# Token mixing and routing, then an expert layer: two stages one after the other, or interleaved in one schedule

### What is the reference?

```python
# per token x (256 values), cut from the reference
n  = layernorm(x)
delta = softplus(n @ W1.T + b1)                 # 256 outputs
Bm, Cm = n @ W2.T + b2, n @ W3.T + b3           # 16 outputs each
x  = x + n * delta * sum(Bm * Cm)               # einsums of the reference, written out
n2 = layernorm(x)
probs = softmax(n2 @ router)                    # 8 experts
weights, indices = top_k(probs, 2)
weights = softmax(weights)
# for the two chosen experts e, weighted and summed:
y_e = (silu(n2 @ gating[e]) * (n2 @ up[e])) @ down[e]     # 256 -> 512 -> 256
out = x + sum(weights[e] * y_e)
```

### What does the change do?

Columns now go through stage 1 in 32 pairs. A first part, the fill (8 slots), has only stage-1 work, with the weights of one expert loaded and split in each slot. Then come 29 slots in which each engine alternates four expert tiles with one pair of columns, the last three of them with the end of the last pairs; then the last 19 tiles alone. As counts grow, VectorE writes a small table of four full tiles for each slot, and one table of 19 for the end. The low part of the down weights is not kept in SBUF: it is written to device memory in the fill, and each tile loads its 512 KB again. The gate and up banks of PSUM exist once, not twice. The mixing product uses the weights as float32 in one matmul where three with high and low parts were used. ScalarE switches its function table twice in a slot. All loops are unrolled. The two copies in `keep` become one. The gate and up low parts are computed by GpSimd, not VectorE.

```diff
-G = 4
-GROUPS = COLS // G
+G = 2
+PAIRS = COLS // G
...
+TURNS = 4
+FROM = 6
+SLOTS = PAIRS + 3
+SLOT_TILES = TURNS * (SLOTS - FROM)
+REST = TILES - SLOT_TILES
...
+    down_low = nc.dram_tensor("down_low", (E, P, DN), f32, kind="Internal").ap()
...
+        gate, up, hbank, xbank2, ybank2, routing = (
+            ctx.enter_context(nc.psum_tensor(name, [P, 512], f32))[:]
+            for name in ("gate", "up", "hbank", "xbank", "ybank", "routing"))
+        xbank, ybank = xbank2[:, 0:D], ybank2[:, 0:D]
...
+                def load_tile(k):
+                    eng.wait_ge(tabled, table_slot(k))
+                    row = eng.value_load(table[0:1, 1, k:k + 1], min_val=0, max_val=DUMMY)
+                    need(eng, tx_done, k - 1)
+                    need(eng, ids_kept, k - 1)
+                    if k < SLOT_TILES and k % TURNS == 0:
+                        pairs = FROM + k // TURNS - 4
+                        eng.wait_ge(*landed(pairs - 1))
+                        eng.wait_ge(*landed(pairs))
+                    elif k == SLOT_TILES:
+                        eng.wait_ge(*landed(PAIRS - 2))
+                        eng.wait_ge(*landed(PAIRS - 1))
+                        eng.wait_ge(padded, 16 * E)
+                def load_low(k):
+                    eng.wait_ge(tabled, table_slot(k))
+                    e = eng.value_load(table[0:1, 0, k:k + 1], min_val=0, max_val=E - 1)
+                    need(eng, down_done, k - 1)
+                    eng.dma_start(dlo[:, k % 2].bitcast(f32),
+                                  down_low[bass.ds(e, 1)].rearrange("a p n -> p (a n)"))\
+                        .then_inc(dlo_in[k % 2], 16)
...
+                def keep(k):
+                    wait_apart(*loaded(k))
+                    if k >= 8:
+                        wait_apart(*added_at(k - 8))
+                    eng.tensor_copy(idw[:, k % 8], xg[:, k % 2, ID:ROW].bitcast(i32)).then_inc(ids_kept, 1)
+                def add(k):
+                    eng.wait_ge(y_ready, k + 1)
+                    if k >= 1:
+                        wait_apart(*added_at(k - 1))
+                    else:
+                        wait_apart(dummies, 32)
+                    eng.indirect_dma_start(out, bass.IndirectOffsetOnAxis(idw[:, k % 8, 0:1].bitcast(u32), 0),
+                                           yt[:, k % 2], None, compute_op=ALU.add).then_inc(added[k % 2], 16)
...
+                def slot(s, i, t):
+                    measures, enters, first, second, third = stages(s)
+                    if 1 <= t <= TILES:
+                        high_h(t - 1)
+                    if 2 <= t:
+                        if t == 2 or (t - 2) % TURNS == 0:
+                            eng.wait_ge(tabled, table_slot(t - 2))
+                        scale_y(t - 2)
+                    if t + 2 < TILES:
+                        high_x(t + 2)
+                    if i == 0 and (first or second or third):
+                        A.preload_act_table_set("natural_log_exp_and_others")
+                        if merged(s):
+                            eng.wait_ge(stats1, s + 2)
+                            eng.wait_ge(stats2, s)
+                            own.mark(A.activation(ln[:], mv[:, :, :, 1], ACT.Ln, bias=EPS))
+                            own.wait()
+                            A.activation(y0[:], ln[:], ACT.Exp, scale=-0.5).then_inc(rs12, 1)
+                        elif second:
+                            eng.wait_ge(stats2, s)
+                            rsqrt(1, rs2)
+                        if third:
+                            exp_logits(s)
+                        if first:
+                            made = softplus_1(s)
+                            made = softplus_2(made)
+                        if third:
+                            exp_gap(s)
+                        if first:
+                            softplus_3(made)
+                        A.preload_act_table_set("silu_and_others")
+                    if i == 1 and second:
+                        norm_x2(s)
+                    if i == 2:
+                        if enters:
+                            norm_x(s)
+                        if second:
+                            copy_xt2(s)
+                    if i == 3 and enters:
+                        copy_xt1(s)
...
+                def plan(k, n, up):
+                    last = n == REST
...
+                def tables(s):
+                    if s + 2 in range(FROM, SLOTS):
+                        plan(TURNS * (s + 2 - FROM), TURNS, 0)
+                    elif s == SLOTS - 2:
+                        plan(SLOT_TILES, REST, P - 1)
...
-                    def product(c):
-                        if c % 2 == 0:
-                            eng.wait_ge(lo1, 2 * g + c // 2 + 1)
-                        zc = psum[c][:, 0:NZ]
-                        T.matmul(zc, ones_row[:], bz[:], start=True, stop=False)
-                        for k in range(DC):
-                            T.matmul(zc, xt_hi[:, c, k], wz[:, 0, k], start=False, stop=False)
-                            T.matmul(zc, xt_hi[:, c, k], wz[:, 1, k], start=False, stop=False)
-                            last = T.matmul(zc, xt_lo[:, c, k], wz[:, 0, k], start=False, stop=k == DC - 1)
-                        if c % 2 == 1:
+                def products(s):
+                    eng.wait_ge(xt1_done, s + 1)
+                    need(eng, z_free, s)
+                    for c in range(G):
+                        zc = z[:, c, 0:NZ]
+                        T.matmul(zc, ones_row[:], bz[:], start=True, stop=False, skip_group_check=True)
+                        for k in range(DC):
+                            last = T.matmul(zc, xt[:, c, k], wz[:, k], start=False, stop=k == DC - 1,
+                                            skip_group_check=True)
+                    last.then_inc(z_done, 1)
...
+                def down(k, e):
+                    hi = down_hi[:, bass.ds(e, 1), :].rearrange("p a n -> p (a n)")
+                    lo = dlo[:, k % 2]
+                    eng.wait_ge(hl_done, k + 1)
+                    need(eng, y_ready, k)
+                    for c in range(FC):
+                        w = slice(c * D, (c + 1) * D)
+                        T.matmul(ybank, ht[:, 0, c], hi[:, w], start=c == 0, stop=False, skip_group_check=True)
+                        T.matmul(ybank, ht[:, 1, c], hi[:, w], start=False, stop=False, skip_group_check=True)
+                    eng.wait_ge(dlo_in[k % 2], 16 * (k // 2 + 1))
+                    for c in range(FC):
+                        w = slice(c * D, (c + 1) * D)
+                        last = T.matmul(ybank, ht[:, 0, c], lo[:, w], start=False, stop=c == FC - 1,
+                                        skip_group_check=True)
...
+                for s in range(-2, FROM):
+                    measures, enters, first, second, third = stages(s)
+                    if first:
+                        products(s)
+                    if third:
+                        ranking(s)
+                    if second:
+                        second_transposes(s)
+                        logit(s)
+                    if enters:
+                        first_transposes(s)
+                experts = {}
+                transpose_x(0)
+                transpose_x(1)
+                experts[0] = expert_of(0)
+                eng.wait_ge(gu_lo, 2 * E)
+                eng.wait_ge(gu_hi, 2 * E)
+                eng.wait_ge(dn_hi, E)
+                eng.wait_ge(xt1_done, FROM + 1)
+                eng.wait_ge(xt2_done, FROM - 1)
+                gate_up(0, experts[0])
+                for t in range(TILES + 2):
+                    s, i = FROM + t // TURNS, t % TURNS
+                    measures, enters, first, second, third = stages(s)
+                    if t + 1 < TILES:
+                        experts[t + 1] = expert_of(t + 1)
+                    if 1 <= t <= TILES:
+                        transpose_h(t - 1)
+                    if t >= 2:
+                        down(t - 2, experts[t - 2])
+                    if t + 2 < TILES:
+                        transpose_x(t + 2)
+                    if i == 0 and first:
+                        products(s)
+                    if i == 1 and third:
+                        ranking(s)
+                    if i == 2 and second:
+                        second_transposes(s)
+                    if i == 3:
+                        if second:
+                            logit(s)
+                        if enters:
+                            first_transposes(s)
+                    if t + 1 < TILES:
+                        gate_up(t + 1, experts[t + 1])
```

More of the change, by code:

```diff
@@ L61, in moe_program @@
     ident = place("ident", [P, P], f32)
[L62 to L97, removed]
+    upper = place("upper", [P, P], bf16)
+    ones = place("ones", [P, P], bf16)
+    table = place("table", [1, 2, TILES + 1], i32)
+    gate_up_hi = place("gate_up_hi", [P, E, GU], f32r)
+    start = at[0]
```

(258 more changed lines are left out.)

1198 lines of the change are left out of this document (516 added, 682 removed).

### What does the profiler show before the change?

How to read it: one execution, slowest core, us unless ns; L and a number is a source line. 1 busy time by engine, 2 the same in 40 slices (tenths; PEclk the granted TensorE clock), 3 DMA queues, 4 the chain that set the end, 5 groups by cost and what they waited for, 6 DMA issues and landing times.

```text
span 996.5 us, 22013 instructions
## 1 busy us (share of the span) xinstructions
PE 862.1 (87%) x5142; PEld 774.1 (78%) x5143; DVE 461.8 (46%) x1418; ACT 457.1 (46%) x945; POOL 430.1 (43%) x582
## 2 busy tenths in 40 slices
PE   3768677776841899999999999999999999999994
PEld 3667567666741788888888888888888888888884
DVE  3777777687745233333333333333333333333331
ACT  4576756757543233434443344443343444334442
POOL 1166565655656134433334443333443333434333
PEclk9676757667665799999999999999999999999998
DMA  3255444543237133333333333333333333333332
GB/s 107 96 173 182 155 161 155 197 150 134 103 107 231 40 60 54 54 55 58 54 58 54 54 54 57 55 57 56 54 54 55 58 54 59 54 53 54 57 56 27
DMA packets 55459, 84.77 MB, mean 85 GB/s; under 512 B 7681, under 2 KB 43522, under 8 KB 55170
## 3 DMA queue, kind: packets, MB, share of 16 engines
q0 software_dynamic: 25584, 35.08, 20.7%
q1 hardware_dynamic: 29842, 49.35, 16.3%
HBM read 39.59 MB, written 44.80 MB: 85 GB/s over the span
## 4 chain that ended last, share of the span: by engine, by line
PE 65%; DMA 1%; issue 0%; POOL 0%; ACT 0%; SPq 0%; DVE 0%; ACTq 0%; POOLq 0%
PE z L1015 12%; PE z L1013 12%; PE z L1014 12%; PE bank L1034 6%; PE bank L1033 6%; PE bank L1035 6%; PE bank L1025 6%; PE bank L995 3%; DMA out<-y,row_ids 1%; DMA xg<-sorted_rows 0%; POOL out L916 0%; ACT y L954 0%; SPq L894 0%; DVE xg_t L967 0%; ACT xg_t L933 0%
## 5 line engine op out<-in xcount | busy, mean ns | idle before, releaser
L916 POOL DMA_INDIRECT out<-y,row_ids x135 | 209.9, 1555 | 407.6 <-ACT y L954 360.3
L1013 PE MATMUL z<-gate_up_hi,xg_t 128*128 x540 | 223.2, 413 | 0.3 <-issue 0.3
L977 DVE TENSOR_TENSOR h<-h,z 128x512 f32<-128x512 f32 x135 | 92.8, 688 | 272.3 <-ACT h L942 267.3
L1015 PE MATMUL z<-gate_up_hi,xg_t 128*128 x540 | 212.6, 394 | 0.0
L1014 PE MATMUL z<-gate_up_lo,xg_t 128*128 x540 | 212.2, 393 | 0.0
L942 ACT ACTIVATE h<-z 128x512 f32<-128x512 f32 x135 | 80.7, 598 | 247.0 <-PE bank L1025 244.2
L369 POOL DMA_INDIRECT sorted_rows<-rows,pos x128 | 131.9, 1031 | 80.3 <-issue 42.4
L1033 PE MATMUL bank<-down_hi,ht 128*128 x540 | 163.1, 302 | 1.6 <-DVE ht L980 1.6
L1034 PE MATMUL bank<-down_lo,ht 128*128 x540 | 152.2, 282 | 0.0
L1035 PE MATMUL bank<-down_hi,ht 128*128 x540 | 152.0, 282 | 0.0
L980 DVE TENSOR_TENSOR ht<-bank,ht 128x512 fp32r<-128x512 f32 x135 | 93.4, 691 | 99.5 <-ACT ht L946 99.5
(11 more groups left out here) (126 smaller groups left out, 1340.6 us busy)
## 6 DMA issues: line engine op xcount, KB each, us to landing
xg<-sorted_rows SPq DMA_DIRECT2D x135, 132.5 KB, 2.1
x<-x_in SPq DMA_DIRECT2D x16, 512.0 KB, 4.0
out<-x SPq DMA_DIRECT2D x16, 512.0 KB, 3.3
gate_up_raw<-gate_up_in SPq DMA_DIRECT2D x12, 512.0 KB, 5.3
down_raw<-down_in SPq DMA_DIRECT2D x12, 256.0 KB, 5.7
out<-y,row_ids POOLq DMA_INDIRECT x135, 3.8
sorted_rows<-rows,pos POOLq DMA_INDIRECT x128
gate_up_raw<-gate_up_in SPq DMA_DIRECT2D x2, 1024.0 KB, 6.8
```

The lines of the kernel that those rows point to most:

```text
L916: eng.indirect_dma_start(out, bass.IndirectOffsetOnAxis(row_ids[:, (u - 2) % 8:(u - 2) % 8 + 1].bitcast(u32), 0), y[:, u % 2], None, compu ...
L1013: T.matmul(bank, xg_t[:, u % 2, 0, c], hi[:, w], start=c == 0, stop=False)
L1015: last = T.matmul(bank, xg_t[:, u % 2, 1, c], hi[:, w], start=False, stop=c == DC - 1)
```

### How fast was the old version?

| | before |
|---|---|
| median of three runs | 996.77 us (995.26 to 996.8) |
| the profiled execution | 998.45 us, its span 996.5 us |
| TensorE busy (matmul) | 862.1 us, 87% of the span |
| VectorE, ScalarE, GpSimd busy | 461.8, 457.1, 430.1 us |
| mean DMA rate over the span | 85 GB/s |
| TensorE's share of the chain that ended last | 65% |

### Faster or slower?

The kernel now needs 5.5% less time.

The changed kernel takes 942.13 us (938.51 to 943.18, median of four runs), the kernel before 996.06 us beside it: a ratio of 0.9452, 95% interval 0.9425 to 0.948, so 54 us faster.

A forecast was written before the change was run, and what follows sets the result against it. TensorE was taken to bound the tiles, stage 1's chain of steps the fill. Fill 112 + 20, pairs 130, tiles 650 and tail 11 us made 923 us; 10 us for contention and stalls gave 933 us, range 885 to 985 us.

The forecast's parts named there:

- The main cause, that stage 1's waits are hidden behind tiles: In the slots mixing pairs and tiles: stage 1's waits vanish behind tiles, and only its TensorE work stays on the path.
- A pair beside tiles at 5 us of TensorE time, 130 us for 26: Stage 1 beside tiles: 4.1 us of full-clock TensorE work plus 1 us, put at 5 us a pair, 130 us for 26.
- 1 us for a float32 product: Stage 1's mixing product in plain float32, which had no profile row: put at 1 us more a pair.
- The fill at eight slots of 14 us and 20 us around them, 132 us: Stage 1 alone at the start: eight one-pair slots of 14 us, 112 us, plus 20 us to start and turn over.
- Contention between the reload of down weights and the chain of adds, 10 us for it and small stalls: In the tiles: loading 512 KB of low parts each makes output adds land later; 10 us for this and small stalls.
- The feared case, adds of 7 us that set the pace of every tile: In the tiles: shared DMA queues make each add 7 us, 1075 us in all; any slower result had chance 0.10.
- The tiles at 650 us and the tail at 11 us: Expert tiles and the kernel's end: 135 tiles at 4.8 us of TensorE each, 650 us, then a tail of 11 us.

### Why was the prediction right, and which of its terms were off?

The prediction was 933 us, faster, with a range of 885 to 985 us; measured were 942.13 us.

**The main cause, that stage 1's waits are hidden behind tiles: right.** The kernel is faster because 26 of 32 pairs of columns run beside expert tiles, where a pair costs little more than its work on TensorE. Without tiles beside them a pair waits on its own chain. Six pairs moved back out from beside tiles made the kernel 67.7 us slower (1009.78 us, already above the 996.6 us of the kernel before), eleven pairs 121.6 us (1063.68 us): 11 us for each pair, on one line. In the traces of these kernels a pair alone takes 15.3 to 15.7 us and a pair beside tiles 4.0 to 4.5 us. Nor did tiles get faster: one takes 4.82 us after and 4.84 us before. The price of a pair alone hangs on the order of its steps: with VectorE's measure of the next columns moved to the end of a fill slot, six pairs moved out cost 45.8 us (987.53 beside 941.69 us), 7.6 us each. Carried on to all 26 pairs, an estimate, the new form with no pair beside tiles would take 942 + 26 x 11.2 = 1233 us, or 942 + 26 x 7.6 = 1140 us in the other order, both far more than the old; so the gain is in the interleaving. The old stage 1 took 17.0 us from one group of four columns to the next (VectorE's gates at 142.54 and 159.58 us), 8.5 us a pair, and at its end TensorE waited 16.7 us for the first tile's rows, where the changed kernel waits 7.9 us. That the new form is dearer alone because slots of two columns pay the same chain for half the work is likely but not shown: the parts of the change (the float32 product, one set of banks, GpSimd's subtractions) were not run one by one.

**A pair beside tiles at 5 us of TensorE time, 130 us for 26: the path right, the sum partly by luck.** The price came from TensorE's busy time in stage 1, taken from clock 0.65 to full clock, and 1 us for a float32 product that no row showed. The stretch from the first tile's gate product to the last up product grew by 128.6 us. Of that the pairs' work beside tiles is about 117 us, 4.5 us a pair, from the time of the slots less four tiles each. The other 11 us are the start of the tiles and the seam to the last table, where the issues of eight pad copies held the tiles' loads back, TensorE waited 4.8 us and then ran at half clock for some matmuls. The float32 products fit within the 4.5 us: four matmul records take 0.97 us for a column at full clock, 0.49 us a product of 288 columns.

```profile
167.76 0.97 PE z L1063 x4
...
896.41 0.23 PE gate L1129
```

The Trainium skill, in "FP8 and Floating Point Precision", section "TensorE Precision Notes", says that true FP32 takes four passes through the array; the trace agrees, with 0.49 us beside 0.23 us for the 512-column product of split weights, 3.8 times per column.

**The fill at eight slots of 14 us and 20 us around them, 132 us: mis-sized.** The first tile's gate product starts at 139.7 us, 7.7 us later. Two things were not seen. The first matmul comes only at 31.6 us: all 8 MB of gate and up weights are issued at once, and the first down weights behind them take 18.96 us to land. With the loads spread out the first mixing product starts 11.6 us sooner, the first tile at 131.5 us, and the kernel takes 935.69 us. And a fill slot is not a sum of TensorE's and ScalarE's steps. From one pair's first transposes to the next it is 13.4 us at first and 17.4 to 18.0 us at the end, 16.0 us in the mean of six. The late ones are a loop of 17.3 us: scatters, their landing (3.8 us), rows that reuse the scattered buffer, a load of x that waits for them (2.7 us), VectorE's steps queued behind that load, scatters again. With the measure of x moved behind those steps the kernel took 941.69 us, no less: VectorE's gate then ran at the same time as GpSimd's subtraction of weights and took 2.98 us instead of 0.89 us.

**Contention between the reload of down weights and the chain of adds, 10 us for it and small stalls: right in kind.** The DMA share in the tiles rose from 0.34 to 0.70, but an add's median landing went only from 3.8 to 4.0 us (the longest took 7.2 us), and leaving 70 MB of reloads out gained 5.4 us (936.74 us). The feared case, adds of 7 us that set the pace of every tile, did not come. The cost of the reload did not come through the adds: in the profiles it is 2.4 us over 25 slots, where TensorE waits longer for the SiLU, and 3.4 us at the seam, where with the reload TensorE's clock falls behind the two waits for rows and in the one profile without it stays up. Why the clock falls in one and not in the other is open.

**The tiles at 650 us and the tail at 11 us: 10 us too short together.** The kernel before ran its first gate product at 328.3 us, not 335 us, so the tiles and what follows took 668 us of its span, and the tail grew by 3 us. Against the span of 939.5 us the fill was put 8 us too short and tiles and tail 10 us too short, while the pairs and the 10 us for stalls together were 11 us too long. That the sum came within 10 us of the measured time is in part these errors cancelling.

### What carries over to other kernels?

Where one stage is bound by its own chain of waits and the next by one engine, running them in one schedule costs little more than the first stage's work on that engine, and the seams: price it by that engine's busy time at the clock of the second stage, not by the first stage's length. What stays outside, here the fill, must be priced as a loop from buffer to buffer, with every DMA landing in it, and not by adding up engine steps. Before a wait is taken away, look at what another engine does during it: here GpSimd's work had been using VectorE's wait.

### What did the runs show of the hardware?

VectorE's scalar-tensor-tensor on 128 x 256 float32 elements takes 0.48 us, and 2.57 us at the longest when it meets one of GpSimd's subtractions (2.34 to 2.50 us each): it is held up for about the whole of the other instruction. Even a step on 128 x 2 elements that otherwise takes 0.16 us took 2.34 us at 25.5 us, where GpSimd's subtraction runs from 25.49 to 27.83 us. Beside the same kind of subtraction (87.94 to 90.28 us) the statistics of x, which read one SBUF operand, kept their time: two of them took 0.76 us at 88.38 us, as where no subtraction ran. The Trainium skill, in "SBUF — State Buffer", section "SBUF: two separate sides", says that a VectorE instruction with two SBUF inputs and a GpSimd instruction that reads SBUF take an exclusive lock on the shared port pair, and that the loser blocks; this trace agrees, in the slowed gate (two SBUF inputs) and in the statistics that were not slowed.

ScalarE's two table loads in a slot, 1.28 us each, lie in its chain between a tile's gate product and the SiLU, and still cost TensorE almost nothing: it waited for the SiLU 6.0 us in all from 142 to 930 us. TensorE's granted clock was 0.61 in the fill, where the engine was busy for 51 of 108 us, and 1.00 beside tiles. At the seam it fell behind waits of 2.58 and 2.26 us; without the reload of down weights it stayed at 1.00 behind waits of 2.44 and 2.20 us.
